# A macaron block on one core: chunk zero's normalisation, a bias product, the weight parts and two row remainders change place

## The chip, the cores and the metric

The kernel runs on one core of one Trainium2 chip. The metric is the device time of one execution, in microseconds (us); the figure of a kernel is the median over several runs.

## The reference, cut to what matters

The input x has 4 sequences of 1024 rows of width 128. Three residual stages follow one another:

- x = x + 0.5 FFN(LN(x)); FFN(z) = (silu(z Wg') * (z Wu')) Wd', hidden width 384, int32 weights times 1/127
- x = x + Attention(LN(x)). Inside it, h = silu(z W1' + b1) W2' + b2, then q, k and v of 16 heads of 64 from h, then a softmax over the keys j < i + 64, then out Wo' + bo
- x = x + 0.5 FFN(LN(x)), with the weights of the first stage

The bias bv of the values goes through the softmax unchanged, as its rows sum to one. So the kernel computes bv Wo' + bo once ("the bias product") and adds it to the residual rows.

## The kernel before, in words

**Stages.** Phase A computes the first feed-forward stage, the second LayerNorm and h, in 8 chunks of 512 rows. Then come 32 turns of attention: 4 sequences by 8 pairs of heads, each of 8 steps (one for each block of 128 queries). Phase D is the last feed-forward stage. x stays on the chip, in `xres`. Each engine (SP for DMA issues, POOL, ACT, DVE, PE) has its own program in program order, and all waits are written out with semaphores; `done(engine, tally, event, t)` waits for an event of chunk t. Nothing reorders the work: the order in these programs is the order of execution.

**Phase A, loop round t.** PE (`feed_forward`, from line 894): `gate_up(t)` is 12 matmuls of 512 columns (lines 847 and 848, a high and a low part of the normalised chunk, gates in banks 1 to 3, ups in 4 to 6); then the transposes of chunk t+1 (line 835), `down(t-1)` in two halves with the transposes of the second LayerNorm between them (lines 855 and 835), and one product of the h network for chunks t-2 and t-3 each (`inner`, `outer`). In round 0, behind `gate_up(0)`, PE also computes the bias product in bank 7 (lines 905 and 906); it waits there for all ten small loads and for the eight blocks of bv that DVE prepares.
ACT: `silus(t)`, `hidden_state(t-3)`, the copy of the transposed chunk t+1 (line 474), the copy for the h network (line 477), `inner(t-2)`. In round 0 it copies the bias product (line 513), in round 1 it copies the query and key weights into high parts (`weight_parts`, line 503, two instructions of 1024 columns).
DVE: `gate(t)` (line 646, three products of silu and up), `layernorm2(t-2)`, `low(t+1)` (the low part, line 639, on which `gate_up(t+1)` waits), `statistics` for chunk t+3, `residual(t-1)`, statistics of the second LayerNorm; at the end of round 2 `weight_rests` (line 658, two subtractions of 1024 columns), from round 3 on `row_rests(t-3)` (line 666, the low part of h, 512 columns). Ahead of round 0 stand the statistics of chunks 0, 1 and 2 (line 621 and 624; those of chunk 2 wait for the third piece of x), `low(0)`, then the wait for the small loads, the scaling of eight blocks by bv (line 689) and of the query weights.
POOL: the reciprocal deviations (lines 404 and 406), the first LayerNorm of every chunk (line 413), `add_bias`.
SP: after the loads it waits for the scaled weights, copies two slots, stores the four weight parts to DRAM (`w_split`, line 344, 512 KB each), then the rows' parts of chunk 0, chunk 1 and so on (`store_rows`, line 324, two DMAs of 256 KB), then `load_parts(1)`, which reads both back for turn 1, then the stores of chunks 6 and 7.

**The hand-over to turn 0.** The weight parts lie in the buffers of k. In round 8 ACT therefore waits, between its copy for the h network and its first copy of turn 0's keys (line 467), until all four weight stores have landed. The row parts lie in the second buffer of q. DVE subtracts the last two chunks' remainders between steps 0 and 1 of turn 0, and ACT waits ahead of the exponentials of step 1 (line 545) until all rows are stored. In a step, PE scores 128 queries against the keys (line 964), DVE masks them (line 724) and takes the row maxima of both heads (line 729), ACT takes the exponentials, DVE the reciprocal of their sums, POOL scales the probabilities.

## Time and profile before

| What | Value |
|---|---|
| Median of 3 runs | 1325.9 us (1325.73 to 1326.67) |
| The profiled execution's own time | 1328.12 us |
| Its span in the trace | 1326.3 us |
| Mean granted clock of TensorE | 0.994 |
| Busy share of the span | PE 95%, DVE 70%, ACT 64%, POOL 87% |
| The chain that ended last, by engine | PE 68%, issue 13%, DVE 9%, ACT 5%, POOL 2% |

Times of the trace run from the span's start. An engine's busy share is a mean over stages with different limits; what a stage is bound by is read from that stretch alone. The chain follows the last instruction back, at each step to what released it.
### The profile page before, as it was taken

To read this page: it belongs to the slowest core of one execution; us is meant where nothing else is said; L and a number is where in the kernel's file an instruction comes from. 1 tells how busy PE (TensorE), PEld (TensorE's weight loads), DVE (VectorE), ACT (ScalarE), POOL (GpSimd) and SP (SyncE) were. 2 spreads that over 40 slices of the span, in tenths; PEclk is the share of its full clock that TensorE was granted. 3 is DMA by queue.
4 is the path that set the end of the run, shared out by engine and by line. 5 is a ranking of instruction groups with operands and counts; after the bars stand their busy time and mean duration, and the time that the engine had idled before them with its cause. 6 is when DMAs were issued, how large, how long until landed. Compare 5 with 4: busy or idle time off the path is not lost.

```text
span 1326.3 us, 35410 instructions
## 1 busy us (share of the span) xinstructions
PE 1263.1 (95%) x11374; PEld 1003.3 (76%) x11374; DVE 935.0 (70%) x2120; ACT 846.8 (64%) x1896; POOL 1156.3 (87%) x1090
## 2 busy tenths in 40 slices
PE   4987999999999999999999999999999999999988
PEld 3765777777777777777777777777777777777777
DVE  4866776777776777777776776777776777776755
ACT  3455666667666666666666666666666667666632
POOL 6837899999999999999999999999999999999983
PEclk9998999999999999999999999999999999999999
DMA  4231122112211111112112211111111112110001
GB/s 138 114 119 61 64 66 65 42 61 64 64 64 64 64 59 32 62 64 64 41 62 64 64 64 64 64 59 32 62 64 64 42 61 64 64 64 7 8 17 48
DMA packets 80961, 80.22 MB, mean 60 GB/s; under 512 B 38049, under 2 KB 65314, under 8 KB 80930
## 3 DMA queue, kind: packets, MB, share of 16 engines
q1 hardware_dynamic: 80930, 79.82, 18.5%
q8 instruction: 17, 0.28, 0.1%
q14 instruction: 14, 0.11, 0.0%
HBM read 47.13 MB, written 8.39 MB: 42 GB/s over the span
## 4 chain that ended last, share of the span: by engine, by line
PE 68%; issue 13%; DVE 9%; ACT 5%; POOL 2%; SPq 1%; DVEq 1%; DMA 1%; ACTq 0%; POOLq 0%
PE banks L986 18%; PE banks L1003 15%; PE banks L964 15%; PE banks L890 5%; DVE negmax L729 5%; PE banks L944 3%; PE banks L855 3%; PE banks L1008 3%; ACT probs L545 2%; DVE banks L724 2%; PE banks L885 2%; PE banks L847 2%; PE banks L848 2%; ACT qt L467 2%; POOL probs L448 1%
## 5 line engine op out<-in xcount | busy, mean ns | idle before, releaser
L448 POOL TENSOR_SCALAR probs<-probs,recips 128x256 f32<-128x256 f32 (+7 forms) x512 | 882.1, 1726 | 106.2 <-DVE recips L734 106.1
L545 ACT ACTIVATE probs<-banks,negmax 128x320 f32<-128x320 f32 (+7 forms) x512 | 399.9, 788 | 66.7 <-DVE negmax L729 56.9
L553 ACT ACTIVATE probst<-banks 128x512 f32<-128x512 f32 (+2 forms) x512 | 266.0, 545 | 276.1 <-PE banks L986 276.1
L729 DVE TENSOR_REDUCE negmax<-banks 128x1 f32<-128x320 f32 (+7 forms) x512 | 393.9, 811 | 32.0 <-PE banks L964 4.2
L986 PE MATMUL banks<-ident,probs 128*128 128x128 f32 x2304 | 331.2, 280 | 1.9 <-DVE probst L741 1.3
L964 PE MATMUL banks<-kt,qt 64*128 64x512 f32 (+4 forms) x2496 | 302.1, 368 | 32.4 <-ACT probs L545 32.4
L986 PEld LDWEIGHTS banks<-ident,probs 128*128 128x128 f32 x2304 | 250.6, 141 | 82.3 <-issue 74.6
L1003 PE MATMUL banks<-probst,vs 128*64 128x128 f32 (+1 forms) x3328 | 279.8, 319 | 0.1
L964 PEld LDWEIGHTS banks<-kt,qt 64*128 64x128 f32 x2496 | 191.9, 186 | 95.0 <-ACT probs L545 52.0
L1003 PEld LDWEIGHTS banks<-probst,vs 128*64 128x64 f32 x3328 | 202.5, 137 | 72.4 <-issue 22.8
L450 POOL TENSOR_SCALAR ends<-probs,recips 128x64 f32<-128x64 f32 x448 | 198.6, 443 | 0.0
L741 DVE COPY probst<-banks 128x512 f32<-128x512 f32 (+2 forms) x224 | 132.5, 592 | 93.3 <-PE banks L986 93.2
L724 DVE TENSOR_TENSOR banks<-banks,mask 128x128 f32<-128x128 f32 (+2 forms) x480 | 119.3, 291 | 84.7 <-PE banks L964 84.6
L890 PE MATMUL banks<-xth,wsplit 128*128 128x512 f32 x372 | 118.6, 427 | 0.0
L545 ACT ACTIVATION_READ_ACCUMULATOR probs<-banks,negmax 128x1 f32 x512 | 103.6, 202 | 0.0
L734 DVE RECIPROCAL recips<-sums 128x2 f32<-128x2 f32 x256 | 41.5, 162 | 77.4 <-ACT probs L545 73.1
L944 PEld LDWEIGHTS banks<-wo_sb,attn 128*128 128x128 f32 x512 | 74.3, 191 | 9.1 <-ACT attn L560 0.7
L944 PE MATMUL banks<-wo_sb,attn 128*128 (+1 forms) x512 | 78.0, 274 | 0.5 <-ACT attn L560 0.5
L560 ACT ACTIVATE attn<-banks 128x256 f32<-128x256 f32 x128 | 48.9, 382 | 45.8 <-PE banks L1008 45.5
L673 DVE SCALAR_TENSOR_TENSOR qt<-banks,bslot,qt 128x512 fp32r<-128x512 f32 x64 | 47.8, 747 | 39.5 <-ACT qt L467 39.5
L1008 PE MATMUL banks<-probst,vh 128*64 128x128 f32 x896 | 70.9, 273 | 0.0
L885 PE MATMUL banks<-wslot,hslot 128*128 128x128 f32 x512 | 70.9, 281 | 0.0
(71 smaller groups left out, 1039.5 us busy)
## 6 DMA issues: line engine op xcount, KB each, us to landing
xth<-h_split SPq DMA_DIRECT2D x62, 512.0 KB, 4.1
hslot<-h_sb SPq DMA_DIRECT2D x32, 512.0 KB, 3.1
wsplit<-w_split SPq DMA_DIRECT2D x31, 256.0 KB, 4.5
vh<-vs SPq DMA_DIRECT2D x64, 112.0 KB, 2.3
h_split<-qt SPq DMA_DIRECT2D x16, 256.0 KB, 2.2
w_split<-kt SPq DMA_DIRECT2D x4, 512.0 KB, 3.8
wslot<-in_wqkvt SPq DMA_DIRECT2D x32, 64.0 KB, 2.5
y<-xres SPq DMA_DIRECT2D x8, 256.0 KB, 2.3
```

The source lines that it names most:

```text
L448: last = nc.gpsimd.tensor_scalar(here, here, recips[:, c, h:h + 1], None, ALU.mult)
L450: last = nc.gpsimd.tensor_scalar(ends[c][:, half(h)], probs[c][:, h, fulls[c] * P:width[c]], recips[:, c, h:h + 1], None, ALU.mult)
L545: nc.scalar.activation(probs[c][:, h, :], src, ACT.Exp, bias=negmax[:, c, h:h + 1], accum_out=sums[:, c, h:h + 1]).then_inc(exped.sem, 1)
L553: nc.scalar.activation(probst[c // 2 % 2][:, 4 * g:4 * g + w, c % 2 * P:(c % 2 + 1) * P], banks[:, TRANSPOSED[g % 2], 0:w * P].rearrange(" ...
L724: last = nc.vector.tensor_tensor(here, here, hidden, ALU.add)
L729: nc.vector.tensor_reduce(negmax[:, c, h:h + 1], rows[:, h, 0:hi], AX.X, ALU.max, negate=True).then_inc(maxed.sem, 1)
L741: nc.vector.tensor_copy(probst[c // 2 % 2][:, 4 * g:4 * g + w, c % 2 * P:(c % 2 + 1) * P], banks[:, TRANSPOSED[g % 2], 0:w * P].rearrange( ...
L890: last = mm(bank, wsplit[:, "qk".index(kind), sw, :], hsplit[sh][:, j * BANK:(j + 1) * BANK], start=t == 0, stop=t == 2)
L944: last = mm(banks[:, ATTEND, (2 + b) * P:(3 + b) * P], attn[:, j, b * P:(b + 1) * P], w, start=True, stop=True)
L964: last = mm(banks[:, SCORE[h] + b, 0:z - a], qt[r][sq][half(h), at_step[c] * P:(at_step[c] + 1) * P], kt[r][sk][half(h), a:z], start=t == ...
L986: last = nc.tensor.transpose(banks[:, TRANSPOSED[g % 2], (t - 4 * g) * P:(t - 4 * g + 1) * P], block, ident[:])
L1003: last = mm(banks[half(h), ATTEND, q], vs[r][:, kb, half(h)], probst[p % 2][:, 2 * kb + h, q], start=(kb == 0), stop=False, skip_group_che ...
```

## The change

1. The first LayerNorm of chunk 0 in phase A moves from POOL to DVE (`first_layernorm`, four instructions), between the statistics of chunks 0 and 1 and ahead of the weights' casts. POOL keeps it for all other chunks.
2. On DVE `low(0)` moves ahead of the statistics of chunk 2. The wait for the small loads, the blocks of bv and the scalings move into round 0, behind `gate(0)`, `low(1)` and the statistics of chunk 3.
3. On PE and ACT the bias product and its copy move from round 0 to round 1, so that the product stands behind `gate_up(1)`.
4. ACT's weight parts become four instructions of 512 columns, one each in rounds 2 to 5; DVE's remainders become four of 512 columns, one each in rounds 3 to 6. The four weight stores on SP move from ahead of `store_rows(0)` to behind `store_rows(4)`.
5. DVE's remainders of chunk 6 come behind step 0 of turn 0, those of chunk 7 behind step 1. ACT's wait for the stored rows moves from ahead of step 1 to ahead of step 2.

```diff
--- before.py
+++ after.py
@@ -338,10 +338,6 @@
 
             for j, src in enumerate((wq_sb, wk_raw)):
                 sp.dma_start(wslot[0][:, j, :], src[:, 0:P]).then_inc(first_slot, 16)
-            for j in range(2):
-                sp.wait_ge(w_low, j + 1)
-                for k in range(2):
-                    sp.dma_start(w_dram[:, j, k, :], w_parts[j][k][:].bitcast(F32)).then_inc(w_stored, 16)
             store_rows(0)
             store_rows(1)
             sp.wait_ge(pa.h.sem, pa.h.after("h", N // CH - 1))
@@ -349,6 +345,11 @@
             load_slots(1, 1)
             for t in range(2, CHUNKS - 2):
                 store_rows(t)
+                if t == 4:
+                    for j in range(2):
+                        sp.wait_ge(w_low, 2 * j + 2)
+                        for k in range(2):
+                            sp.dma_start(w_dram[:, j, k, :], w_parts[j][k][:].bitcast(F32)).then_inc(w_stored, 16)
 
             sp.wait_ge(pa.gu.sem, pa.gu.after(f"u{HB - 1}", CHUNKS - 1))
             sp.wait_ge(w_stored, 16 * 4)
@@ -423,7 +424,7 @@
             def feed_forward(ph):
                 for t in range(3):
                     rstd_of(ph, "ln1", t)
-                    if t < 2:
+                    if t == 1 or (t == 0 and ph is pd):
                         layernorm(ph, t)
                 if ph is pa:
                     nc.gpsimd.memset(vh[:], 0.0).then_inc(zeroed, 1)
@@ -495,12 +496,12 @@
                     act.wait_ge(h_stored[t % 2], 16 * 2 * (t // 2))
                 nc.scalar.activation(h_parts[0][:, t % 2 * CH:(t % 2 + 1) * CH], h_sb[:, chunk(t)], ACT.Copy).then_inc(pa.h_high.sem, 1)
 
-            def weight_parts():
+            def weight_parts(k):
 
                 act.wait_ge(bq_scaled, 2)
                 act.wait_ge(loaded, 16 * 10)
-                for j, src in enumerate((wq_sb, wk_raw)):
-                    nc.scalar.activation(w_parts[j][0][:], src, ACT.Copy).then_inc(w_high, 1)
+                j, cols = k // 2, slice(k % 2 * BANK, (k % 2 + 1) * BANK)
+                nc.scalar.activation(w_parts[j][0][:, cols], (wq_sb, wk_raw)[j][:, cols], ACT.Copy).then_inc(w_high, 1)
 
             def feed_forward(ph):
                 if ph is pa:
@@ -508,11 +509,11 @@
                 for t in range(CHUNKS + 3):
                     if t < CHUNKS:
                         silus(ph, t)
-                    if ph is pa and t == 0:
+                    if ph is pa and t == 1:
                         act.wait_ge(bo_done, 1)
                         nc.scalar.activation(bo_all[:], banks[:, WORK, 0:P], ACT.Copy).then_inc(bo_done, 1)
-                    if ph is pa and t == 1:
-                        weight_parts()
+                    if ph is pa and 2 <= t < 6:
+                        weight_parts(t - 2)
                     if ph is pa and 0 <= t - 3 < CHUNKS:
                         hidden_state(t - 3)
                     if t + 1 < CHUNKS:
@@ -582,7 +583,7 @@
                             take(tc, g, ti)
 
             for c in range(STEPS):
-                if c == 1:
+                if c == 2:
                     for k in range(2):
                         act.wait_ge(h_stored[k], 16 * CHUNKS)
                 step(c, 0, 0, carry=False)
@@ -632,6 +633,13 @@
                                                    rstd["ln2"][t % 3][:, k:k + 1], ALU.subtract, ALU.mult)
                 last.then_inc(pa.norm["ln2"].sem, 1)
 
+            def first_layernorm():
+
+                done(dve, pa.rstd["ln1"], "r", 0)
+                for k in range(CT):
+                    nc.vector.tensor_scalar(xn["ln1"][0][:, k, :], xres[:, k * D:(k + 1) * D], mv["ln1"][0][:, k, 0:1],
+                                            rstd["ln1"][0][:, k:k + 1], ALU.subtract, ALU.mult).then_inc(pa.norm["ln1"].sem, 1)
+
             def low(ph, t):
 
                 done(dve, ph.copied["ln1"], "c", t)
@@ -651,11 +659,11 @@
                 nc.vector.scalar_tensor_tensor(out=here, in0=banks[:, DOWN, :], scalar=0.5 * FS * FS, in1=here,
                                                op0=ALU.mult, op1=ALU.add).then_inc(ph.x1.sem, 1)
 
-            def weight_rests():
-
-                for j, src in enumerate((wq_sb, wk_raw)):
-                    dve.wait_ge(w_high, j + 1)
-                    nc.vector.tensor_tensor(w_parts[j][1][:], src, w_parts[j][0][:], ALU.subtract).then_inc(w_low, 1)
+            def weight_rests(k):
+
+                dve.wait_ge(w_high, k + 1)
+                j, cols = k // 2, slice(k % 2 * BANK, (k % 2 + 1) * BANK)
+                nc.vector.tensor_tensor(w_parts[j][1][:, cols], (wq_sb, wk_raw)[j][:, cols], w_parts[j][0][:, cols], ALU.subtract).then_inc(w_low, 1)
 
             def row_rests(t):
 
@@ -678,17 +686,13 @@
                     for t in range(3):
                         dve.wait_ge(x_loaded[t], 16)
                         statistics(ph, "ln1", t)
+                        if t == 1:
+                            low(ph, 0)
                         if t == 0:
+                            first_layernorm()
                             dve.wait_ge(ints_loaded, 16 * 3)
                             nc.vector.tensor_copy(wff[:], iload[:, 0:2 * HID].rearrange("p (j n) -> p j n", n=P)).then_inc(weights_ready, 1)
                             nc.vector.tensor_copy(wdn[:], iload[:, 2 * HID:3 * HID].rearrange("p (j n) -> p j n", n=P)).then_inc(weights_ready, 1)
-                if ph is pa:
-                    low(ph, 0)
-                    dve.wait_ge(loaded, 16 * 10)
-                    for g in range(PAIRS):
-                        nc.vector.tensor_scalar(bvx[:, g, :], bvx[:, g, :], bv_sb[:, g:g + 1], None, ALU.mult).then_inc(bvx_ready, 1)
-                    nc.vector.tensor_scalar(bqk_sb[:, :, 0], bqk_sb[:, :, 0], DH ** -0.5, None, ALU.mult).then_inc(bq_scaled, 1)
-                    nc.vector.tensor_scalar(wq_sb, wq_sb, DH ** -0.5, None, ALU.mult).then_inc(bq_scaled, 1)
                 for t in range(CHUNKS + 2):
                     if t < CHUNKS:
                         gate(ph, t)
@@ -698,12 +702,18 @@
                         low(ph, t + 1)
                     if t + 3 < CHUNKS:
                         statistics(ph, "ln1", t + 3)
+                    if ph is pa and t == 0:
+                        dve.wait_ge(loaded, 16 * 10)
+                        for g in range(PAIRS):
+                            nc.vector.tensor_scalar(bvx[:, g, :], bvx[:, g, :], bv_sb[:, g:g + 1], None, ALU.mult).then_inc(bvx_ready, 1)
+                        nc.vector.tensor_scalar(bqk_sb[:, :, 0], bqk_sb[:, :, 0], DH ** -0.5, None, ALU.mult).then_inc(bq_scaled, 1)
+                        nc.vector.tensor_scalar(wq_sb, wq_sb, DH ** -0.5, None, ALU.mult).then_inc(bq_scaled, 1)
                     if 0 <= t - 1 < CHUNKS:
                         residual(ph, t - 1)
                         if ph is pa:
                             statistics(pa, "ln2", t - 1)
-                        if ph is pa and t == 2:
-                            weight_rests()
+                        if ph is pa and 3 <= t < 7:
+                            weight_rests(t - 3)
                         if ph is pa and 3 <= t <= CHUNKS:
                             row_rests(t - 3)
                         if ph is pa and t == CHUNKS:
@@ -791,10 +801,9 @@
             queries_keys_low("q0", 0, 0, FIRST["q0"])
             queries_keys_low("q1", 0, 0, FIRST["q1"])
             for c in range(STEPS):
-                if c == 1:
-                    for t in range(CHUNKS - 2, CHUNKS):
-                        row_rests(t)
                 step(c, 0, 0, carry=False)
+                if c in (0, 1):
+                    row_rests(CHUNKS - 2 + c)
             with dve.Fori(0, TURNS // 2 - 1) as i2:
                 for c in range(STEPS):
                     step(c, i2 * 2 + 1, 1)
@@ -897,7 +906,7 @@
                 for t in range(CHUNKS + 3):
                     if t < CHUNKS:
                         gate_up(ph, t)
-                    if ph is pa and t == 0:
+                    if ph is pa and t == 1:
                         pe.wait_ge(loaded, 16 * 10)
                         pe.wait_ge(consts, 2)
                         pe.wait_ge(bvx_ready, PAIRS)
```

## Rows read from the trace of the kernel before

**Rows 1.** The chain of waits of the first 170 us, its shares by line.

```profile
by line: PE banks L855 10.3%; PE banks L964 7.2%; PE banks L986 7.2%; issue 6.4%; PE banks L847 6.3%; PE banks L848 6.1%; SPq L303 5.6%; ACT probs L545 5.2%; PE banks L1003 5.0%; PE banks L835 4.0%; DMA vs<-in_wqkvt 3.1%; PE banks L863 3.1%
```

**Rows 2.** Timeline, 0 to 30 us: start, duration, engine, line, operation, [idle before <-releaser].

```profile
6.95 3.62 POOL L413 TENSOR_SCALAR xn_ln<-xres,mv_ln,rstd_ln 128x128 f32<-128x128 f32 x4 [0.21 <-POOL rstd_ln L406]
...
8.60 0.38 DVE L624 BATCH_NORM_AGGREGATE mv_ln<-stats_ln 128x2 f32<-128x6 f32 x4
...
11.85 0.60 ACT L474 ACTIVATE xth<-banks 128x512 fp32r<-128x512 f32 x1 [8.74 <-PE banks L835]
...
14.41 0.87 DVE L621 BATCH_NORM_STATS2 stats_ln<-xres 128x6 f32<-128x128 f32 x4 [5.43 <-DMA xres<-in_x]
...
15.61 0.66 DVE L639 TENSOR_TENSOR xth<-banks,xth 128x512 fp32r<-128x512 f32 x1
...
16.42 0.77 PE L847 MATMUL banks<-xth,wff 128*128 128x512 f32 x1 [4.61 <-DVE xth L639]
...
19.81 1.74 DVE L689 TENSOR_SCALAR vs<-vs,bv_sb 128x128 f32<-128x128 f32 x8 [3.54 <-DMA vs<-in_wqkvt]
...
20.71 0.40 PE L848 MATMUL banks<-xth,wff 128*128 128x512 f32 x1
...
21.69 2.02 PE L905 MATMUL banks<-wo_sb,vs 128*128 128x128 f32 x16 [0.59 <-DVE vs L689]
...
22.14 1.87 DVE L646 TENSOR_TENSOR probst<-gated,banks 128x512 f32<-128x512 f32 x3
...
24.06 0.66 PE L835 MATMUL banks<-ident,xn_ln 128*128 128x128 f32 x4
...
26.13 0.50 PE L847 MATMUL banks<-xth,wff 128*128 128x512 f32 x1 [1.41 <-DVE xth L639]
```

**Rows 3.** Timeline, 30 to 75 us: third chunk's gates, and two later chunks.

```profile
33.61 0.48 PE L847 MATMUL banks<-xth,wff 128*128 128x512 f32 x1
...
41.85 0.23 POOL L404 TENSOR_SCALAR veps_ln<-mv_ln 128x4 f32<-128x4 f32 x1
...
43.18 0.92 POOL L404 TENSOR_SCALAR veps_ln<-mv_ln 128x4 f32<-128x4 f32 x1
...
54.64 1.12 DVE L631 TENSOR_SCALAR xn_ln<-xres,mv_ln,rstd_ln 128x128 f32<-128x128 f32 x4
...
56.15 0.60 PE L835 MATMUL banks<-ident,xn_ln 128*128 128x128 f32 x4
```

**Rows 4.** Busy time in two chunks: stretch, its length, then PE, PEld, DVE, ACT, POOL, clock.

```profile
41.16:50.32 9.16, 8.27 (x50) 6.54 (x49) 8.76 (x28) 4.55 (x8) 8.98 (x10) 1.00 0.56 229
...
50.30:58.36 8.06, 8.06 (x50) 6.52 (x49) 7.10 (x27) 4.55 (x8) 7.49 (x10) 1.00 0.18 68
```

**Rows 5.** The same view, two microseconds around 29 us, with the granted clock.

```profile
28.00:30.00 2.00, 2.00 (x6) 1.54 (x6) 0.61 (x1) 1.74 (x4) 1.76 (x3) 0.50 0.00 0
```

**Rows 6.** The same view, one microsecond of the weight stores; the last column is GB/s.

```profile
47.00:48.00 1.00, 0.14 (x2) 0.00 (x0) 1.00 (x5) 0.24 (x1) 1.00 (x2) 1.00 1.01 414
```

**Rows 7.** Timeline, 73 to 100 us: the end of the first phase.

```profile
84.03 0.66 DVE L666 TENSOR_TENSOR qt<-h_sb,qt 128x512 fp32r<-128x512 f32 x1
...
90.13 0.69 ACT L467 ACTIVATE kt<-banks,bslot 128x512 fp32r<-128x512 f32 x1 [1.67 <-PE banks L887]
...
93.18 1.12 DVE L631 TENSOR_SCALAR xn_ln<-xres,mv_ln,rstd_ln 128x128 f32<-128x128 f32 x4
```

**Rows 8.** Timeline, 98 to 126 us: the first steps of the first turn.

```profile
101.31 1.29 DVE L666 TENSOR_TENSOR qt<-h_sb,qt 128x512 fp32r<-128x512 f32 x2
...
102.03 1.82 SPq L324 DMA_DIRECT2D h_split<-qt  x4
...
102.91 2.35 DVE L729 TENSOR_REDUCE negmax<-banks 128x1 f32<-128x1024 f32 x2
...
106.04 1.11 ACT L545 ACTIVATE probs<-banks,negmax 128x1024 f32<-128x1024 f32 x1 [4.85 <-DMA h_split<-qt]
...
111.20 0.63 ACT L545 ACTIVATE probs<-banks,negmax 128x448 f32<-128x448 f32 x1 [2.86 <-DVE negmax L729]
```

## The prediction

> **What bounds the kernel now.** I read the page first: TensorE is busy nearly throughout, and most of the chain that ended last is its own. The change touches nothing in turns 1 to 31 or in phase D, so what counts is how much earlier turn 0 reaches its steady state. The chain of waits of the first 170 us shows where TensorE does not set the pace: a blocked DMA issue (L303), the landing of the small loads (`vs<-in_wqkvt`), then matmuls [rows 1]. The timeline of the start has three stalls. `low(0)` stands behind the statistics of chunk 2, which wait 5.43 us for x; TensorE then gets the small loads' bias blocks late, and so `gate_up(1)` starts only at 26.13 [rows 2]. The middle is TensorE's, apart from one chunk of 9.16 us beside the usual 8.06, where the weight remainders run [rows 4]. At the hand-over ACT waits 4.85 us for the stored rows ahead of step 1 [rows 8].
>
> **A, the start.** Four DVE normalisations cost 1.12 [rows 3]; begun where POOL began, 6.95, they end at 8.07, not at 10.57 (6.95 + 3.62) [rows 2]. Transposes and copy took from 10.57 to 12.45 (11.85 + 0.60) [rows 2], 1.88, so the copy is there at 9.95. DVE's casts and statistics of chunk 1 ended at 8.98 (8.60 + 0.38) [rows 2]; they move back by 1.12 and about 0.1 of waiting for POOL's deviation, to 10.2. `low(0)` (0.66) ends at 10.9, and with the 0.15 between 16.27 and 16.42 `gate_up(0)` starts at 11.0 instead of 16.42. It takes what it took, 16.42 to 21.11, so until 15.7 [rows 2]. DVE now has the statistics of chunk 2, behind x, to about 15.7 as before; `gate(0)` (1.87) ends at 17.6, `low(1)` (0.66) at 18.3, and `gate_up(1)` starts at 18.4 instead of 26.13 [rows 2]. POOL's normalisation of chunk 1 is no later than before, as 3.62 ahead of it are gone.
> The wait for the small loads now has only round 0's tail ahead of it on DVE: the blocks of bv still run from 19.81 to 21.55 [rows 2]. Behind it are queued the scalings, SP's slot copies and `gate(1)`, which starts about 22.2 and is first needed by `down(1)` in round 2. TensorE reaches the bias product behind `gate_up(1)`, at about 23, so this wait costs nothing while `gate_up(1)` covers it. But the product itself, once beside the wait, now stands on the path ahead of the transposes of chunk 2: 24.06 - 21.69 = 2.37 [rows 2]. From the start of `gate_up(1)` to that of `gate_up(2)` the kernel took 33.61 - 26.13 = 7.48 [rows 2, 3]; 18.4 + 7.48 + 2.37 = 28.25, 5.4 earlier. ACT's copy of the product, 0.3, goes beside the transposes.
> One thing can eat into it. Around 28 to 30 us the granted clock was 0.50, its level of 1.2 GHz, after TensorE had idled 1.41 us ahead of 26.13 [rows 2, 5]. The new gap, about 16.4 to 18.4, is longer. I take 5.0. Ends: 2.0, if 3 us more of this stretch's cost come from the lower level, and 6.4, if no low stretch occurs (half of the 2.00 at 0.50 comes back on 5.4).
>
> **B, the weight parts.** The chunk at 41.16 loses its 9.16 - 8.06 = 1.1 [rows 4]. In exchange four chunks get a quarter each, 512 columns at 0.65 (half of 1.29) [rows 8]. DVE has 8.06 - 7.10 = 0.96 free per chunk [rows 4], but not in the right place: `layernorm2` ends at 55.76 (54.64 + 1.12) and TensorE's transposes want it at 56.15 [rows 3], so 0.65 - 0.39 = 0.26 each, 1.0 in all. B is +0.1. Ends: +1.1 (hidden entirely) and -1.5 (each quarter bare, 4 x 0.65, less 1.1). ACT's quarters, about 0.6 each, lie in its idle time (4.55 busy of 8.06 [rows 4]) and cost nothing.
> POOL suffers while DVE subtracts: one of its tiny instructions took 0.92 at 43.18 against 0.23 at 41.85 [rows 3]. The Trainium skill, "SBUF — State Buffer", section "Who interferes with whom", says that a DVE instruction with two SBUF inputs and a GpSimd instruction that reads SBUF exclude each other for the whole instruction; the row agrees. By that rule each quarter also stops DVE or POOL for the other's instruction, the second rival below.
>
> **C, the weight stores.** Before, they had landed long before round 8. Now SP issues them behind `store_rows(4)`, that is after the remainder that ends at 84.69 [rows 7]. SP has no work behind them but `store_rows(5)`, due after 91, and `load_parts(1)`. Four row stores (1.05 MB) took from 102.03 to 106.04, 4.0, from first issue to the engine that waited [rows 8]. Now 2 x 0.26 + 4 x 0.52 = 2.62 MB go; the further 1.57 MB at 414 GB/s [rows 6] take 3.8. First issue 84.75, landing 84.75 + 7.8 = 92.55. ACT wants the buffers at 90.13 [rows 7]. It waits 2.4; behind it are queued the two copies of k, DVE's remainders of k and, in DVE's order, `layernorm2(7)`, which at 93.18 [rows 7] followed them directly. So a new stall on the path: -2.3. Ends: -1.0 (the row stores ahead cost nothing) and -4.6 (all at the 0.26 MB per us of the four row stores: 10 us).
>
> **D, turn 0.** Between the exponentials of steps 0 and 1 DVE does one remainder less ahead of the maxima: their first reduction ends half of 2.35 after 2.91 - 0.65, at 103.45 [rows 8], and the exponentials of step 1 no longer wait for the stores: 103.5 instead of 106.04, 2.5 earlier. Step 2 would follow as before, 111.20 - 106.04 = 5.16 later, at 108.7 [rows 8]. But the last remainder now starts behind these exponentials (two of 1.11 and a reciprocal, so about 106), ends at 106.6, and its two stores need 4.0 less half the bytes at about 0.4 MB per us, 2.7: 109.4. ACT waits 0.7 ahead of step 2, with the keys' copy of turn 1 behind it. Gain 111.20 - 109.4, I take 1.7. Ends 0 and 2.5. `value_halves` on SP is wanted only at step 3.
>
> **Sum.** 5.0 + 0.1 - 2.3 + 1.7 = 4.5 us earlier. The profiled execution took 1328.12 for a span of 1326.3, and would take 1323.6; the median of the runs lies 2.2 below that execution, so I subtract from the median: 1325.9 - 4.5 = 1321.4.
>
> **Rivals.**
> - The stores are no worse than C's better end: -1.0 in place of -2.3, 1320.1. For it: DMA runs at 414 GB/s when it is full. Against: the landing must be within 1.1 us of ACT's wish.
> - DVE or POOL paces chunks 3 to 6: B = -1.5, 1323.0. For it: the 0.92 above, and POOL's 7.49 of 8.06 [rows 4]. Against: POOL works two chunks ahead.
> - TensorE's lower level takes most of the start: A = 2.0, 1324.4, within the noise. For it: the longer gap. Against: the kernel before went through the same level here, and its price is already within the 7.48.
> - Step 2 waits as long as step 1 did, so that part 5 does not do what it says: D = 0, 1323.1. Against: scores and maxima now run beside the stores.
> - Slower: the weight stores land far later. Each us beyond 92.55 costs one; without C the sum is 6.8, so from a wait of 6.8, a landing at 97, 12.2 us after the first issue, the kernel is slower than before, and at 99.6 by over 0.2%, 1328.6. This asks for about 0.2 MB per us, under even the 0.26 above, with a queue that is otherwise empty.
>
> **How the numbers follow.** 0.2%, 2.65 us, is about what a measurement of this kernel can tell from no change. Chances: forecast 0.55 (1320.0 to 1322.8), rivals in order 0.10, 0.12, 0.10, 0.08, 0.05. Faster by over 0.2% means below 1323.25: the forecast, the first, and 0.13 of the second and fourth, 0.78. Slower 0.05, the rest 0.17. The range 1318.8 to 1324.6 holds all but the slow case and the far ends, where several terms reach their bounds together.
>
> **What would show it.** In the profile after: `gate_up(0)` at 11, `gate_up(1)` at about 18.4 and `gate_up(2)` at about 28.5; the bias product directly behind `gate_up(1)`, with no wait for DVE; no chunk of 9 us; ACT's first copy of k waiting some 2.4 us for `w_split`; the exponentials of step 1 following the maxima, those of step 2 waiting less than 1 us for `h_split`; from there on all turns 4 to 5 us earlier. It is wrong if `gate_up(2)` comes later than 31, if the copies of k wait over 4 us, or if turn 1 starts no earlier than before.

## The result, and the profile after

The changed kernel takes 1321.3 us (median of 6 runs, 1319.19 to 1322.70) beside 1326.24 for the kernel before (6 runs, 1325.73 to 1328.64): a ratio of 0.9959, with a 95% interval of 0.9946 to 0.9972. It is 4.9 us faster; 4.5 were forecast. The total came out nearly as forecast, but its terms did not: two gains were forecast too small, two terms too favourably, and the errors cancelled in part.

The profiled execution took 1320.83 for a span of 1319.1. Its span is 7.2 shorter than the one of before, 2.3 more than the medians differ: the execution of before also went through a stretch at a granted clock of 0.52 to 0.63 at 1262 to 1266 us, in code that the change does not touch, and this one had none at the corresponding place. So I compare by stages of the start and not by spans.

The timeline of the changed kernel, 5 to 30 us; it answers to [rows 2, 3]:

```profile
6.84 1.11 DVE L640 TENSOR_SCALAR xn_ln<-xres,mv_ln,rstd_ln 128x128 f32<-128x128 f32 x4 [1.60 <-POOL rstd_ln L407]
...
10.70 0.76 PE L856 MATMUL banks<-xth,wff 128*128 128x512 f32 x1 [1.50 <-DVE xth L647]
...
18.37 0.50 PE L856 MATMUL banks<-xth,wff 128*128 128x512 f32 x1 [1.41 <-DVE xth L647]
...
19.92 1.77 DVE L708 TENSOR_SCALAR vs<-vs,bv_sb 128x128 f32<-128x128 f32 x8 [0.41 <-DMA vs<-in_wqkvt]
...
21.03 0.40 PE L857 MATMUL banks<-xth,wff 128*128 128x512 f32 x1
...
21.84 2.02 PE L914 MATMUL banks<-wo_sb,vs 128*128 128x128 f32 x16 [0.41 <-DVE vs L708]
...
24.20 0.66 PE L844 MATMUL banks<-ident,xn_ln 128*128 128x128 f32 x4
...
27.30 0.48 PE L856 MATMUL banks<-xth,wff 128*128 128x512 f32 x1
```

DVE normalises chunk 0 in 1.11 instead of POOL's 3.62, `gate_up(0)` starts at 10.70 instead of 16.42, `gate_up(1)` at 18.37 instead of 26.13, `gate_up(2)` at 27.30 instead of 33.61: 6.31 us are won here. The product stands directly behind `gate_up(1)`, but it waits 0.41 for the last of DVE's blocks. Those begin when the small loads land, at 19.9, as before, so the loads still have a say in the start.

The same stage's busy time by stretches (length, then PE, PEld, DVE, ACT, POOL, granted clock, DMA), four chunks of the middle and six places of two microseconds; the chunks answer to [rows 4], 28 to 30 to [rows 5], and 18 to 22 is `gate_up(1)`:

```profile
18.00:20.00 2.00, 1.63 (x7) 1.37 (x8) 1.55 (x10) 0.86 (x2) 2.00 (x3) 1.00 0.48 195
20.00:22.00 2.00, 1.59 (x8) 1.01 (x7) 2.00 (x10) 0.71 (x2) 1.92 (x4) 1.00 0.00 0
...
28.00:30.00 2.00, 2.00 (x11) 1.60 (x10) 1.93 (x10) 1.95 (x4) 1.20 (x2) 1.00 0.00 0
34.84:42.90 8.06, 8.06 (x50) 6.52 (x49) 6.62 (x26) 5.07 (x9) 7.64 (x10) 1.00 0.00 1
42.90:51.08 8.18, 8.18 (x50) 6.55 (x49) 7.80 (x28) 5.07 (x9) 7.32 (x9) 1.00 0.18 67
51.08:59.29 8.21, 8.21 (x51) 6.56 (x49) 6.68 (x20) 5.07 (x9) 7.52 (x10) 1.00 0.38 137
59.29:67.45 8.16, 8.16 (x50) 6.55 (x49) 6.63 (x20) 4.55 (x8) 3.27 (x4) 1.00 0.38 137
...
88.00:90.00 2.00, 2.00 (x6) 0.77 (x5) 1.37 (x5) 1.77 (x3) 0.56 (x1) 0.61 0.53 88
90.00:92.00 2.00, 2.00 (x6) 1.01 (x5) 0.75 (x1) 0.77 (x2) 0.71 (x1) 0.53 1.01 394
...
102.00:104.00 2.00, 1.85 (x7) 1.27 (x8) 1.06 (x4) 0.09 (x2) 1.51 (x1) 0.53 0.12 46
104.00:106.00 2.00, 2.00 (x7) 1.21 (x8) 1.36 (x4) 0.00 (x0) 2.00 (x2) 0.50 0.59 220
```

The chunk of 9.16 is gone; the ones that got a quarter took 8.16 to 8.21 where 8.06 is the rule. The clock column is the other thing to see: 1.00 in the start, where 0.50 was feared, but 0.53 to 0.61 at 88 to 92 and 0.50 to 0.53 at 102 to 106. Those are, in whole or in part, the level of 1.2 GHz, behind two waits. The timeline of the hand-over, 78 to 107 us, shows them; it answers to [rows 7, 8]:

```profile
78.04 0.81 SPq L324 DMA_DIRECT2D h_split<-qt  x2
78.89 3.13 SPq L352 DMA_DIRECT2D w_split<-kt  x4
...
82.53 0.69 DVE L659 SCALAR_TENSOR_TENSOR xres<-banks,xres 128x512 f32<-128x512 f32 x1 [2.09 <-PE banks L864]
...
85.72 0.69 ACT L468 ACTIVATE kt<-banks,bslot 128x512 fp32r<-128x512 f32 x1 [3.93 <-DMA w_split<-kt]
...
87.03 1.12 PE L876 MATMUL banks<-y,w_sb 128*128 128x512 f32 x2 [1.96 <-ACT y L489]
...
96.44 0.42 ACT L546 ACTIVATE probs<-banks,negmax 128x192 f32<-128x192 f32 x1
...
99.79 1.11 ACT L546 ACTIVATE probs<-banks,negmax 128x1024 f32<-128x1024 f32 x1 [2.44 <-DVE negmax L739]
...
102.15 1.49 PE L973 MATMUL banks<-kt,qt 64*128 64x448 f32 x6 [2.69 <-ACT probs L546]
102.21 0.69 DVE L674 TENSOR_TENSOR qt<-h_sb,qt 128x512 fp32r<-128x512 f32 x1
...
106.07 0.63 ACT L546 ACTIVATE probs<-banks,negmax 128x448 f32<-128x448 f32 x1 [3.98 <-DMA h_split<-qt]
```

ACT's first copy of k now waits for `w_split` (before it waited 1.67 for TensorE [rows 7]); the exponentials of step 1 follow DVE's maxima and not the stores; those of step 2 wait for the stores of the last rows. The chain that ended last, 76 to 110 us, holds both landings (start, time on the chain):

```profile
80.87 4.82 DMA w_split<-kt
...
103.30 2.70 DMA h_split<-qt
```

So the gain, before less after, went: 6.31 at `gate_up(2)`; 6.68 at the last chunk's residual (89.21 and 82.53); 3.84 at the exponentials of step 0 (100.28 and 96.44); 6.25 at step 1 (106.04 and 99.79); 5.13 at step 2 (111.20 and 106.07); 5.37 at the first exponentials of turn 1 (139.62 and 134.25).

### The profile page after: what moved, and what is told of

Its sections match the earlier page's. It is cut to its first block, busy times and chain, and to the rows that moved or that the text cites. A ratio compares the mean times of both kernels' runs of the same rounds, so it can differ in the third digit from the quotient of the medians.

```text
span 1319.1 us, 35416 instructions
## 1 busy us (share of the span) xinstructions
PE 1264.3 (96%) x11374; PEld 1003.1 (76%) x11374; DVE 936.3 (71%) x2126; ACT 846.4 (64%) x1898; POOL 1152.6 (87%) x1086
## 4 chain that ended last, share of the span: by engine, by line
PE 68%; issue 13%; DVE 9%; ACT 5%; POOL 1%; SPq 1%; DMA 1%; DVEq 1%; ACTq 0%; POOLq 0%
PE banks L995 18%; PE banks L1012 15%; PE banks L973 15%; PE banks L899 5%; DVE negmax L739 5%; PE banks L953 3%; PE banks L864 3%; PE banks L1017 3%; ACT probs L546 3%; DVE banks L734 2%; PE banks L894 2%; ACT qt L468 2%; PE banks L856 1%; PE banks L857 1%; POOL probs L449 1%
```

## The experiments

My theory after this reading, as it stood ahead of the runs: A is larger than predicted since no low clock struck `gate_up(1)`; the late weight stores (C) cost more than their wait, since the lower level follows it; part 5 (D) pays, but only up to the landing of the last stores; the quarters (B) are a small gain. The diffs are against the changed kernel, except where it is said, and `...` marks lines left out.

**e1_stores_early** puts the weight stores in pairs where their quarters are ready, to take away the wait at the first copy of k. Its new function `store_weights(j)` waits for the remainders of pair j and issues the two stores.

```diff
...
             store_rows(0)
             store_rows(1)
+            store_weights(0)
...
-                if t == 4:
-                    for j in range(2):
...
+                if t == 3:
+                    store_weights(1)
```

> The change, but the weight stores go out in two pairs, behind the row stores of chunks 1 and 3. Theory (the weight stores land 2.3 us after ACT wants the buffers of k, and TensorE falls to its lower level in that stall): ACT's first copy of k no longer waits for them, no low stretch of TensorE ahead of turn 0, 2.3 to 3.4 us faster than the change: 1317.9 to 1319.0. Rival (layernorm2 of the last chunk, through POOL, sets the end of the first phase anyway): 1321, as the change.

Measured: 1317.56, ratio 0.9938 [0.9925, 0.9952]; 0.0021 below the change's own ratio, or 2.8 us. Its timeline (80 to 105 us) and two stretches of its busy time:

```profile
83.59 0.69 ACT L472 ACTIVATE kt<-banks,bslot 128x512 fp32r<-128x512 f32 x1 [1.67 <-PE banks L900]
...
93.75 0.42 ACT L550 ACTIVATE probs<-banks,negmax 128x192 f32<-128x192 f32 x1
...
104.10 0.63 ACT L550 ACTIVATE probs<-banks,negmax 128x448 f32<-128x448 f32 x1 [4.70 <-DMA h_split<-qt]
```

```profile
88.00:90.00 2.00, 2.00 (x8) 0.80 (x7) 0.75 (x1) 1.45 (x3) 1.11 (x1) 1.00 0.39 72
90.00:92.00 2.00, 1.22 (x3) 0.30 (x2) 0.75 (x1) 1.72 (x3) 0.00 (x0) 1.00 1.01 393
```

The copy waits 1.67 for TensorE, as before the change, and the clock is 1.00 at 88 to 92. From the copy to step 0 it takes 10.16 (93.75 - 83.59) as against 10.15 before (100.28 - 90.13) and 10.72 with the late stores (96.44 - 85.72). So at step 0 the late stores cost the change 2.8 in these two executions (96.44 - 93.75, and 0.13 for `gate_up(2)`, which is later here); how much of it is the wait and how much the clock follows under C below. Behind step 0 the two part again. The moment of step 2 is still set by `h_split`, and there e1 is only 1.97 ahead (104.10 and 106.07). At the first exponentials of turn 1 it is 3.37 ahead (130.88 and 134.25): its clock was back at 1.00 from 110 us on, that of the change only from 116. That the medians also differ by 2.8 is partly chance, and by the times alone the two intervals just overlap.

**e2_rests_between** undoes part 5: both remainders ahead of step 1, ACT's wait there too.

```diff
-                if c == 2:
+                if c == 1:
...
+                if c == 1:
+                    for t in range(CHUNKS - 2, CHUNKS):
+                        row_rests(t)
                 step(c, 0, 0, carry=False)
-                if c in (0, 1):
-                    row_rests(CHUNKS - 2 + c)
```

> The change, but both last row remainders stand between steps 0 and 1 of turn 0 again, and ACT waits ahead of step 1. Theory (the move gives 1.3 to 1.7): 1322.6 to 1323.0, exponentials of step 1 waiting 4.8 us for the row stores. Rival (what the move gives is lost again to TensorE's lower level in turn 0): 1321.3.

Measured: 1323.7, 0.9977 [0.9966, 0.9988] (11 runs); the intervals of this and the change overlap. From step 0 to step 2 it takes 11.69 (98.41 to 110.10), with the change 9.63, before 10.92. Part 5 pays, by 1.3 (against before) to 2.1 (against this run) in the traces. The 2.4 between the medians are more than I expected, and not only part 5: the profiled execution here also met a clock of 0.54 to 0.60 at 18 to 22, which the change's did not, and its small loads landed later (DVE's blocks began at 22.11, in the change at 19.92). Step 1's exponentials waited for four stores that landed 4.8 after their first issue (100.16 to 104.94), before 4.0; why is open.

**e3_weights_whole** undoes part 4: whole copies and remainders of the weights, stores early as before.

```diff
+                    if ph is pa and t == 1:
+                        weight_parts()
-                    if ph is pa and 2 <= t < 6:
-                        weight_parts(t - 2)
...
-                        if ph is pa and 3 <= t < 7:
-                            weight_rests(t - 3)
+                        if ph is pa and t == 2:
+                            weight_rests()
```

> The change, but the weight parts and remainders are whole again, in rounds 1 and 2, and the stores ahead of the rows'. Theory (the quarters give at most 0.8, the late stores cost 2.3 to 3.4): 1318.5 to 1319.8, one chunk of 9.1 us and no wait for the weight stores. Rival (the quarters are worth their 1.1 and the late stores cost nothing): 1322.4.

Measured: 1320.8, 0.9960 [0.9946, 0.9973]: no different from the change. My theory missed: with the stores early again I expected to gain about what e1 gains. Its timeline, 24 to 29 us, and two chunks:

```profile
24.87 1.05 ACT L503 ACTIVATE kt<-probs 128x1024 fp32r<-128x1024 f32 x1
25.82 1.05 ACT L503 ACTIVATE kt<-vs 128x1024 fp32r<-128x1024 f32 x1
26.76 0.59 ACT L474 ACTIVATE xth<-banks 128x512 fp32r<-128x512 f32 x1
27.38 0.69 DVE L646 TENSOR_TENSOR xth<-banks,xth 128x512 fp32r<-128x512 f32 x1 [2.84 <-ACT xth L474]
...
28.13 0.50 PE L855 MATMUL banks<-xth,wff 128*128 128x512 f32 x1 [0.20 <-DVE xth L646]
```

```profile
28.13:36.42 8.29, 7.11 (x46) 6.11 (x47) 7.85 (x34) 2.77 (x5) 6.24 (x9) 1.00 0.00 0
36.42:45.59 9.17, 8.27 (x51) 6.56 (x49) 8.77 (x28) 4.56 (x8) 8.99 (x10) 1.00 0.56 230
```

With the bias copy in round 1, ACT's two whole copies (1.05 each) stand behind it and ahead of the copy of chunk 2, which starts at 26.76; with the change it started at 24.90. DVE's `low(2)` and `gate_up(2)` follow at once, 0.83 later than with the change, the next chunk is 0.75 longer, and the chunk of 9.17 is back. The last chunk's residual is at 84.46 against 82.53. Of these 1.93, 0.39 are not the copies': the small loads landed a little later here, so the transposes behind the product began at 24.59 for 24.20. So the quarters are worth 1.5 in this place, because part 3 puts the old copies onto the path. That uses up most of what the early stores give back: at step 0 this kernel is 0.90 ahead of the change (95.54 and 96.44), at turn 1 0.31 (133.94 and 134.25), too little to measure. Parts 3 and 4 are not independent terms.

**e4_bias_first** puts the bv blocks, the product and its copy back into round 0 (but keeps the other moves).

```diff
+                if ph is pa:
+                    dve.wait_ge(loaded, 16 * 10)
+                    for g in range(PAIRS):
...
                 for t in range(CHUNKS + 2):
                     if t < CHUNKS:
                         gate(ph, t)
...
-                    if ph is pa and t == 1:
+                    if ph is pa and t == 0:
                         pe.wait_ge(loaded, 16 * 10)
```

> The change, but DVE scales the bias blocks and the query weights ahead of gate(0) again, and the bias product stands behind gate_up(0). Theory (the early low part of chunk 0 gives nothing while the small loads, landed at 19.8, hold gate(0) and the product): gate_up(1) at about 26.1 again, 1326.5 to 1327.6. Rival (the early normalisation and low part carry the gain): gate_up(1) at about 21, 1323.

Measured: 1328.78, 1.0019 [1.0004, 1.0033]: slower than before the change, in the direction that I expected and further. Its timeline, 19 to 29 us, and a stretch of it:

```profile
19.83 1.79 DVE L699 TENSOR_SCALAR vs<-vs,bv_sb 128x128 f32<-128x128 f32 x8 [4.45 <-DMA vs<-in_wqkvt]
...
21.77 3.75 PE L914 MATMUL banks<-wo_sb,vs 128*128 128x128 f32 x16 [5.66 <-DVE vs L699]
...
28.70 0.79 PE L856 MATMUL banks<-xth,wff 128*128 128x512 f32 x1 [1.41 <-DVE xth L647]
```

```profile
22.00:24.00 2.00, 2.00 (x10) 2.00 (x11) 2.00 (x4) 0.00 (x0) 0.00 (x0) 0.50 0.11 33
```

DVE and TensorE reach the small loads sooner and only wait longer for them: TensorE idles 5.66, and behind that the product takes 3.75 at a clock of 0.50 instead of 2.02. `gate_up(1)` starts at 28.70, 10.3 after the change's. An early start of chunk 0 is worth nothing while something of round 0 waits for loads that land at 19.8.

**e5_pool_norm** gives chunk 0's normalisation back to POOL.

```diff
-                    if t == 1 or (t == 0 and ph is pd):
+                    if t < 2:
...
-                            first_layernorm()
```

> The change, but POOL normalises chunk 0 of the first phase again. Theory (the early low part matters only as far as the bias blocks, ready at 21.7, do not set the pace): the low part of chunk 0 about 2 us later, gate_up(1) at about 19.7 instead of 18.4, the bias product about 0.9 to 1.3 later: 1322.2 to 1322.6. Rival (the third piece of x, landed at 14.4, sets gate(0) anyway): 1321.3, no difference.

Measured: 1322.05, 0.9963 [0.9950, 0.9976], not to be told from the change. In the trace `gate_up(0)` starts at 13.14, `gate_up(1)` at 20.42, `gate_up(2)` at 28.86: DVE's normalisation is worth 2.44, 2.05 and 1.56 at these three places. So 4.75 of A's 6.31 come from parts 2 and 3.

**e6_late_wait** moves ACT's wait for the stored rows to step 4 of turn 0; **e7_early_late** joins e1 and e6.

```diff
-                if c == 2:
+                if c == 4:
                     for k in range(2):
                         act.wait_ge(h_stored[k], 16 * CHUNKS)
```

> The change, but ACT's wait for the stored rows stands ahead of step 4 of turn 0 instead of step 2; its first write into those buffers comes at step 5. Theory (after the change step 2 waits 1.2 us too long for the last two stores): 1.2 us faster, 1319.5 to 1320.3, no wait for the stores in the profile. Rival (score, maxima or POOL's scaling follow so closely that the wait only moves): 1321.3.

> The change with both: the weight stores in two pairs behind the row stores of chunks 1 and 3, and ACT's wait ahead of step 4. Theory (the two stalls add, and behind the early stores step 2 waited 1.9 us): 1315.6 to 1316.4. Rival (TensorE's lower level in turn 0 takes the second gain back): 1317.6, as with the early stores alone.

Measured: e6 1319.07, 0.9943 [0.9930, 0.9956]; e7 1317.9, 0.9930 [0.9917, 0.9943]. e6 fell a little below what was expected, though its interval overlaps the change's, and its step 2 follows its maxima: from step 0 to step 2 it takes 7.91 (95.73 to 103.64) for 9.63. Another 1.08 of its trace's lead comes from the hand-over, where this execution met no low clock (under C). e7 missed what the theory gave, and its rival, that the lower level takes the gain back, is near the measurement. The trace bears that out. After step 1's exponentials TensorE idles 2.69 us, as it did at 102.15 after the change. From step 0 to step 2 e7 takes 1.84 less than e1 (8.51 and 10.35), but from there to the first exponentials of turn 1 1.57 more (28.35 and 26.78). Two stretches of e7's turn 0:

```profile
100.00:102.00 2.00, 1.23 (x6) 0.83 (x6) 0.82 (x3) 0.71 (x2) 0.89 (x1) 0.54 0.06 12
102.00:104.00 2.00, 2.00 (x7) 1.07 (x7) 1.64 (x4) 0.43 (x1) 2.00 (x1) 0.50 0.34 128
```

**e8_filled**, **e9_filled_twice** and **e10_filled_start** keep e7 and give TensorE products that nobody reads in its idle time: five in step 1 (e8); three in step 1 and two in step 3 (e9); as e9, with one more ahead of `gate_up(1)` (e10). Each such product shows as two passes. The diff is what e9 adds to e7.

```diff
+                if c in (1, 3) and not carry:
+                    for _ in range(3 if c == 1 else 2):
+                        mm(banks[:, TRANSPOSED[c // 2], :], ident[:], wo_sb[:].rearrange("p g n -> p (g n)")[:, 0:BANK], start=True, stop=True)
```

> As the kernel with early stores and late wait, and TensorE computes five products of 512 columns that nobody reads (into a bank that is free until step 3) behind its work of step 1, where it idled 2.7 us ahead of its low stretch. Theory (that stretch of 10 to 14 us at 1.2 GHz in turn 0 is a price of the idle time and lies on the path): no low stretch there or a shorter one, 1 to 3 us faster than without the filling, 1313.0 to 1315.0. Rival (maxima and exponentials set the pace of turn 0, not TensorE): as without.

> Early stores, late wait, and fillings of the right size: ten passes took 4.46 us, 0.43 to 0.45 each, so three products (six passes, 2.6 us) in the 2.8 us idle of step 1 and two (1.7 us) in the 2.7 us idle of step 3. Theory (TensorE's lower level in turn 0 is the price): scores of step 2 no later than without filling, no low stretch between 95 and 125 us, 1.4 to 2.4 faster than with early stores and late wait alone: 1315.5 to 1316.5. Rival (the chain of scores, maxima and exponentials sets turn 0 at either level): 1317.9.

> As the kernel with two fillings, and one product nobody reads in the 1.4 us gap ahead of gate_up(1). Theory (the gap decides whether TensorE falls to its lower level in gate_up(1), as it did in four of nine profiles, at 1.4 to 2.1 us): no low stretch there, gate_up(2) at 27.3 to 27.7, up to 1.9 faster than with two fillings: 1314.0 to 1315.5. Rival (the low stretch comes from the first matmuls at 8 and 10.7, not from this gap): gate_up(2) at 27.3 or 28.7 as before, no difference.

Measured: e8 1318.45, 0.9936 [0.9923, 0.9949]; e9 1315.5, 0.9922 [0.9908, 0.9935]; e10 1314.53, 0.9920 [0.9907, 0.9934]. e8's ten passes overran the idle time, so that step 2's scores began 7.24 behind step 0's exponentials (94.08 to 101.32), in e7 5.71 (95.06 to 100.77), and ahead of step 3 TensorE idled 2.72 and fell to 0.51 (110 to 112 us); it gained nothing. In e9 six passes fill it. Its busy time in the same stretches, and its timeline from 95 us:

```profile
100.00:102.00 2.00, 0.98 (x8) 0.59 (x10) 0.93 (x3) 1.68 (x5) 2.00 (x2) 1.00 0.55 213
102.00:104.00 2.00, 2.00 (x17) 1.44 (x16) 1.69 (x4) 0.73 (x2) 2.00 (x1) 1.00 0.03 8
```

```profile
95.28 2.74 PE L1050 MATMUL banks<-wo_sb,ident 128*128 128x512 f32 x6
98.13 0.88 PE L977 MATMUL banks<-kt,qt 64*128 64x448 f32 x6
```

The clock stays at 1.00 and step 2's scores take 0.88 instead of 1.49. From step 0 to the first exponentials of turn 1, e7 took 36.86 (95.06 to 131.92), e9 34.72 (92.42 to 127.14) and e10 34.73 (93.46 to 128.19): 2.1 are won in turn 0. What differs there is TensorE's activity in these gaps alone. All ten profiled executions without such products idle 2.69 or more ahead of step 2's scores and go through 0.50 behind that; the three with them stay at 1.00 until step 3. So that the low level followed the idle time is shown for this place. It does not follow every idle time of that length. Ahead of step 3's scores the kernel before and e11 (below) idle the same 2.72:

```profile
117.84 0.71 PE L964 MATMUL banks<-kt,qt 64*128 64x320 f32 x6 [2.72 <-ACT probs L545]
...
116.93 0.71 PE L969 MATMUL banks<-kt,qt 64*128 64x320 f32 x6 [2.72 <-ACT probs L550]
```

The first fell to 0.50 behind it (120 to 122 us), the second stayed at 1.00. Nor do products alone give the shorter time: 1.5 of the 2.1 fall between step 2 and turn 1 (28.35 and 26.82), and e1 and e11, whose clock had recovered by 110 and 112 us, took 26.78 there without any.

At the start, `gate_up(1)` of e10 began behind 1.49 of idle time at 17.91 and ran at 1.00, and `gate_up(2)` began at 27.14; but e9 met no low level there either, without the product, so one execution does not show that the product did it. The medians are 2.4 apart, the ratios only 0.0008, and their intervals overlap: by the times alone e9 can't be told from e7, nor e10 from e9. Against the change e9 and e10 are clear: their intervals end at 0.9935 and 0.9934, its own begins at 0.9946. e10, the fastest, is 0.80% faster than the kernel before.

**e11_before_quarters** is the kernel before with part 4's quarters alone, the stores placed as in e1. The diff is against the kernel before.

```diff
-                    if ph is pa and t == 1:
-                        weight_parts()
+                    if ph is pa and 2 <= t < 6:
+                        weight_parts(t - 2)
...
-                        if ph is pa and t == 2:
-                            weight_rests()
+                        if ph is pa and 3 <= t < 7:
+                            weight_rests(t - 3)
```

> The kernel before with the weight parts in quarters alone (the stores early, in two pairs, so that nothing waits for them). Theory (in the kernel before the whole parts of ACT lay in idle time, and the quarters give back 0.1 of each chunk): 0.4 to 0.8 faster than before, 1325.3 to 1325.8, chunks of about 8.2 us where they run. Rival (the quarters are worth the 1.9 us that the whole parts cost within the change): 1324.2.

Measured: 1325.02, 1.0004 [0.9993, 1.0015]: no difference. In its trace the way from `gate_up(2)` to the last residual takes 55.20 (33.11 to 88.31), before 55.60 (33.61 to 89.21): 0.40, as in the change (55.23, from 27.30 to 82.53). So the quarters alone are worth 0.4, by one execution of each; the 1.5 of e3 exist only beside part 3. At turn 1 this execution is 2.55 ahead of the one before, but the rest is not the quarters': 0.50 lie ahead of `gate_up(2)`, and 1.64 behind step 2, where the clock differed.

## Why the total held and its terms did not, point by point

**A, the start: mis-sized, 6.31 for 5.0.** `gate_up(0)` (10.70 for 11.0) and `gate_up(1)` (18.37 for 18.4) came as worked out. What failed is the stretch behind them. I took the 7.48 of before as `gate_up(1)`'s price, with its low clock in it, and made a further deduction of 0.4 for a longer gap. The gap did not become longer: it was 1.41, as before. Measured: `gate_up(1)` took 3.06 to the end of its last issue (18.37 to 21.43), where the kernel before took 4.45 to its transposes (26.13 to 30.58, by its timeline): 1.39 less. Against that stands the wait of 0.41 for DVE's blocks, which I had put at nothing under a slower `gate_up(1)`; that cover had gone. The product's 2.36 (21.84 to 24.20) was as predicted, 2.37. With the 5.36 of gain predicted before the deduction (33.61 - 28.25) this is 6.34, 0.03 from what was measured. That there is no low stretch here is not a property of the change: e2, e6, e7 and e8, with the same start, met one at 18 to 22 in their profiled executions; the change, e1, e3 and e9 did not. From `gate_up(1)` to `gate_up(2)` the four with it took 9.77 to 10.88; the change took 8.93, e1 9.14, e9 9.21. In e6 and e8 (9.83 and 9.77) the product did not wait, so there the low level costs 0.8 to 0.9 against the change; in e2 and e7 (10.88 and 10.66) the small loads also landed later, with DVE's blocks from 22.11 and 21.46. The third rival, A at 2.0, is wrong in size, but names a real spread between executions, of about one microsecond by the clock and up to one more by the loads.

**B, the weight parts: right in kind, 0.37 for 0.1.** The 1.1 of the long chunk are gone. The quarters cost 0.74 in all: 0.35 in the chunks from 42.90 to 67.45 (24.55; before, from 50.32 to 74.52, 24.20) and 0.39 behind them (15.08 to the last residual; before 14.69); 0.19 for each, I had 0.26. The second rival, four bare quarters, is out. The timeline, 43 to 46 us, shows POOL's tiny instruction beside a quarter:

```profile
43.06 0.23 POOL L405 TENSOR_SCALAR veps_ln<-mv_ln 128x4 f32<-128x4 f32 x1 [0.41 <-DVE mv_ln L625]
...
44.65 0.66 DVE L666 TENSOR_TENSOR kt<-probs,kt 128x512 fp32r<-128x512 f32 x1
...
44.93 0.46 POOL L405 TENSOR_SCALAR veps_ln<-mv_ln 128x4 f32<-128x4 f32 x1 [0.52 <-DVE mv_ln L625]
```

It took 0.46 and ended at 45.39, just behind DVE's end at 45.31; 0.92 it was beside the whole remainder [rows 3]. The Trainium skill, "SBUF — State Buffer", section "Who interferes with whom", has a DVE instruction with two SBUF inputs contend with a GpSimd instruction that reads SBUF, over a shared pair of ports that is an exclusive lock; the rows agree in so far as POOL ended 0.08 behind DVE. But POOL works ahead, and nobody waited for these 0.2. What I missed is on ACT: "cost nothing" is true of the quarters, but not of the whole copies that they replace, once the bias copy moved in front of them (e3).

**C, the weight stores: the wait right, its price not, -2.84 for -2.3.** First issue to landing took 7.65 (78.04 to 85.69); 7.8 was worked out. ACT waited 2.27 longer than it would have (85.72 against 90.13 - 6.68); 2.4 was worked out. But I booked the wait itself as the loss and stopped there. From the last chunk's residual to the exponentials of step 0 it takes 11.07 before (89.21 to 100.28) and 11.08 in e1, which has no such wait. e6 has the late stores and the wait of the change, but its clock stayed up:

```profile
88.00:90.00 2.00, 1.59 (x6) 0.53 (x5) 1.75 (x5) 1.39 (x3) 0.17 (x1) 1.00 0.37 47
90.00:92.00 2.00, 2.00 (x8) 0.79 (x7) 0.75 (x1) 1.74 (x3) 1.10 (x1) 1.00 0.95 360
```

It took 12.83 (82.90 to 95.73), and so did e4 and e5 (12.84 and 12.83), also at 1.00. So the wait of 2.27 alone costs 1.76; the rest comes back behind the copy. The change took 13.91 (82.53 to 96.44) and e2 13.79, both with 0.52 to 0.62 on the clock: 1.0 to 1.1 more. TensorE idled 1.96 or 1.97 in all five (in the change ahead of 87.03), so the lower level followed this wait in two executions of five; what decides it is open. The forecast counted neither what comes back nor the clock, and that -2.3 lies between the two cases is luck. The first rival (-1.0) and the slower one (a landing 12.2 after the first issue) are both out; C's sign is confirmed by e1.

**D, turn 0: 1.29 for 1.7.** Step 1 gained 2.41 (6.25 - 3.84); 2.5 was predicted. Step 2 would have followed 5.16 behind, at 104.95, and waited until 106.07, so 1.12 and not 0.7: two stores landed 3.15 after their first issue, at 102.92, and not 2.7. The term mis-sized is that landing, and "less than 1 us" in the list of signs is just missed. D had no term for the low level in turn 0 either, and that did no harm only because both kernels met it: from step 2 to the first exponentials of turn 1 it took 28.42 before and 28.18 in the change, and 26.78 to 26.82 in e1, e9, e10 and e11. The fourth rival, D = 0, is out (e2).

**The sum.** 6.31 + 0.37 - 2.84 + 1.29 = 5.13 at step 2, by one execution; the medians give 4.9, 4.5 were forecast. The two errors of A and B, 1.6, and those of C and D, 0.95, cancelled in part. With the clock at 1.00 behind the hand-over, as in e6, the sum would by estimate have been about 1 more (13.91 - 12.83). Of the signs listed, the product's wait (0.41 for none) and `gate_up(2)` (27.30 for about 28.5) also missed. The total hides all that, and so it is the milestones that tell whether the reasons held.

## What to carry to other kernels

When buffers' last stores are pushed later on a queue, find who next writes those buffers and work out the landing from the first issue; the work moved off the middle of this kernel came back as a wait at the hand-over, and starting the stores where their data are ready (e1) took it away, worth 1.8 or 2.8 us as the clock stayed up behind the wait or fell. After every new wait ask also what TensorE's clock does behind it. And parts of a change are not always a sum: moving one instruction ahead of others on an in-order engine can put a long-harmless neighbour on the path, as the whole weight copies here.

## What the runs showed of the hardware

The granted clock fell to the lower level behind some waits of TensorE: in the change it idled 2.69 ahead of step 2's scores, and they ran at 0.53; where six passes of unread products (2.74) stood in that time the clock stayed at 1.00. The length of the wait does not settle it: behind 2.72 ahead of step 3 the clock fell in the kernel before and not in e11, and behind 1.96 at the hand-over in two executions of five. At the start, too, it was a matter of the single execution. In e2, e6, e7 and e8 the matmuls of `gate_up(0)` went from 0.63 to 0.39 on the way, so it ended sooner, TensorE idled 1.91 to 2.31 ahead of `gate_up(1)`, and that ran at the lower level. In the change, e1 and e3 all twelve took 0.63 or more, the idle time was 1.41, and `gate_up(1)` ran at 1.00. In e9 they also became faster, but x landed earlier, the idle time was again 1.41, and no low level followed. The kernel before had 1.41 too and met it [rows 2, 5], so the length of that gap alone doesn't settle it; what does is open. Beside the first matmuls' 0.63 the clock column shows 1.00 (12 to 14 us), so there the durations are to be read and not the column.

Landings were less regular than their bytes suggest: the last two row stores of 256 KB took 3.15 from first issue to ACT in the change and 3.9 in e1 (100.24 to 104.10); the last four took 4.0 before and 4.8 in e2.
